# Delta rule: turned inputs and results laid out per tile in DRAM, one transfer each way in place of four

## The edit

In DRAM, the turned input and the turned result of the delta rule, which the context attention reads, become arrays of 16 tiles x 128 partitions x 4 blocks x 256 columns, in place of 512 channels x 2 sequences x 2048 tokens. One tile is then one contiguous stretch of 4 KB on each partition; before, a transfer of one block of 128 channels moved two runs of 512 bytes on each. The four loads, and the four stores, of a tile become one of 512 KB. The context attention's four loads of a tile become one likewise. The input's new layout is made on the host. SyncE's step is written as three functions and keeps its order: columns, rows, store. `pipelined(sp, STEPS, 4, step, 2)` gives the same unrolled steps and the same loop as before (6 steps ahead of the loop, 4 behind it).

```diff
-        xT_view = xT_in.rearrange("(k p) b t -> p k b t", p=P)
-        xT_out_view = xT_out.rearrange("(k p) b t -> p k b t", p=P)
+        xT_view = xT_in.rearrange("s p k n -> s p (k n)")
+        xT_out_view = xT_out.rearrange("s p k n -> s p (k n)")
...
+                def load_columns(n):
+                    wait(sp, projected, n, len(GROUPS), -len(GROUPS))
+                    sp.sem_inc(passed, 1)
+                    sp.dma_start(xT_sb[:, n.parity].rearrange("p k n -> p (k n)"), xT_view[n.slot()].rearrange("s p n -> (s p) n")).then_inc(xT_here[n.parity], 16)
+                    if isinstance(n.index, int) and n.index == 0:
+                        load_weights()
+
+                def load_rows(n):
+                    wait(sp, norm.done, n, norm.OPS, norm.SUMMED - norm.OPS)
+                    sp.sem_inc(passed, 1)
+                    sp.dma_start(x_sb[:], x_view[tokens(n)]).then_inc(x_here, 16)
+
+                def store(n):
+                    wait(sp, newT_kept, n, B, B)
+                    sp.sem_inc(passed, 1)
+                    sp.dma_start(xT_out_view[n.slot()].rearrange("s p n -> (s p) n"), newT[:].rearrange("p k b t -> p (k b t)")).then_inc(newT_stored, 16)
+                    sp.dma_start(x_out_view[tokens(n)], new[:]).then_inc(new_stored, 16)
+
                 def step(n):
-                    if n:
-                        wait(sp, projected, n, len(GROUPS), -len(GROUPS))
-                        sp.sem_inc(passed, 1)
-                        for k in range(KB):
-                            sp.dma_start(xT_sb[:, n.parity, k].rearrange("p (b t) -> p b t", b=B), xT_view[:, k, :, tokens(n)]).then_inc(xT_here[n.parity], 16)
...
-                        for k in range(KB):
-                            sp.dma_start(xT_out_view[:, k, :, tokens(t)], newT[:, k]).then_inc(newT_stored, 16)
-                        sp.dma_start(x_out_view[tokens(t)], new[:]).then_inc(new_stored, 16)
-
-                pipelined(sp, STEPS, LAG + 1, step)
+                    t1, t2, t3, t4 = n.back(1), n.back(2), n.back(3), n.back(4)
+                    if n:
+                        load_columns(n)
+                    if t2:
+                        load_rows(t2)
+                    if t4:
+                        store(t4)
+
+                pipelined(sp, STEPS, 4, step, 2)
...
-                        here(pe, xT_here, n, 16 * KB)
+                        here(pe, xT_here, n, 16)
...
-    xT = [scratch(f"xT_{k}", (D, B, S + (k == 2))) for k in range(5)]
+    xT = [scratch(f"xT_{k}", (D, B, S + (k == 2)) if k else (S // P, P, KB, B * P)) for k in range(5)]
...
-    a = {"x": i["x"], "xT": i["x"].transpose(2, 0, 1)}
+    a = {"x": i["x"], "xT": i["x"].reshape(B, S // P, P, KB, P).transpose(1, 4, 3, 0, 2).reshape(S // P, P, KB, B * P)}
```

More of the change, by code:

```diff
@@ L401, in step @@
                 def step(n):
+                    t1, t2, t3, t4 = n.back(1), n.back(2), n.back(3), n.back(4)
                     if n:
-                        wait(sp, projected, n, len(GROUPS), -len(GROUPS))
-                        sp.sem_inc(passed, 1)
-                        for k in range(KB):
-                            sp.dma_start(xT_sb[:, n.parity, k].rearrange("p (b t) -> p b t", b=B), xT_view[:, k, :, tokens(n)]).then_inc(xT_here[n.parity], 16)
-                        if isinstance(n.index, int) and n.index == 0:
-                            load_weights()
@@ L420, in _ @@
-                pipelined(sp, STEPS, LAG + 1, step)
+                        load_columns(n)
[4 more added lines that the diff above has]
+                pipelined(sp, STEPS, 4, step, 2)
                 sp.wait_ge(new_stored, 16 * STEPS)
-                sp.wait_ge(newT_stored, 16 * KB * STEPS)
+                sp.wait_ge(newT_stored, 16 * STEPS)
             @block.gpsimd
@@ L720, in keep_new @@
                     wait(act, newT_made, n, B, b + 1)
-                    wait(act, newT_stored, n, 16 * KB, 0)
+                    wait(act, newT_stored, n, 16, 0)
                     act.activation(newT[:, :, b], b_out.rearrange("p (k t) -> p k t", k=KB), ACT.Copy).then_inc(newT_kept, 1)
```

## What the kernel has to compute

```python
def _short_conv(x, w, b):
    xp = jnp.pad(x, ((0, 0), (K - 1, 0), (0, 0)))
    y = b
    for i in range(K):
        y = y + w[:, i] * xp[:, i:i + x.shape[1], :]
    return y

k = _short_conv(x @ Wk.T + bk, wk_conv, bk_conv)   # q and v alike
beta = jax.nn.sigmoid(x @ Wbeta.T + bbeta)
...
def step(S, inp):                                   # S: 16 heads of 32 x 32
    q_t, k_t, v_t, b_t = inp
    pred = jnp.einsum('bhk,bhkv->bhv', k_t, S)
    S = S + b_t[..., None, None] * (k_t[..., None] * (v_t - pred)[..., None, :])
    o_t = jnp.einsum('bhk,bhkv->bhv', q_t, S)
    return (S, o_t)
```

## Where the time went without the edit

| | before |
|---|---|
| time, median of 3 | 3096.87 us |
| the profiled execution's own time | 3098.91 us |
| its span | 3097.1 us |
| TensorE's matmul, busy | 2633.6 us (85%) |
| VectorE, busy | 2300.6 us (74%) |
| ScalarE, busy | 1370.0 us (44%) |
| VectorE busy, 377 to 895 us of the delta rule | 433.03 us of 518.00 |
| TensorE's matmul busy, the same stretch | 442.35 us of 518.00 |
| granted clock of TensorE, the same stretch | 0.94 |
| DMA engines' mean share, the same stretch | 0.13 |

### Its profile

How to read it: one execution, slowest core, us unless ns; L and a number is a source line. 1 busy time by engine, 2 the same in 40 slices (tenths; PEclk the granted TensorE clock), 3 DMA queues, 4 the chain that set the end, 5 groups by cost and what they waited for, 6 DMA issues and landing times. The chain is left out here.

```text
span 3097.1 us, 87367 instructions
## 1 busy us (share of the span) xinstructions
PE 2633.6 (85%) x35356; PEld 1859.4 (60%) x35356; DVE 2300.6 (74%) x4033; ACT 1370.0 (44%) x2496; POOL 537.4 (17%) x659
## 2 busy tenths in 40 slices
PE   7788888887887579999999948978599998968886
PEld 5566666666665457766777624444467676645664
DVE  3898978888788317777877838878487777815887
ACT  6666666655664112222222216544455556511221
POOL 2132233222331100000000000027100000002442
PEclk9899999999997689999999978989799999988888
DMA  3001111111110140111111134449512121152321
GB/s 88 10 18 31 58 31 31 31 31 58 31 31 24 57 164 27 29 55 55 54 54 54 41 127 177 177 158 338 150 44 80 55 81 55 55 171 61 102 81 55
DMA packets 229621, 234.41 MB, mean 76 GB/s; under 512 B 24112, under 2 KB 157872, under 8 KB 229296
## 3 DMA queue, kind: packets, MB, share of 16 engines
q1 hardware_dynamic: 229296, 229.70, 23.2%
HBM read 136.84 MB, written 92.81 MB: 74 GB/s over the span
## 5 line engine op out<-in xcount | busy, mean ns | idle before, releaser
L710 ACT ACTIVATE delta_product<-delta_line,delta_conv_w 128x256 f32<-128x256 f32 x576 | 247.2, 497 | 0.0
L1246 PE MATMUL ctxatt_banks<-ctxatt_xT,ctxatt_wq 128*128 128x256 f32 x1024 | 232.4, 380 | 2.9 <-ACT ctxatt_qT L1322 2.1
L1285 PE MATMUL ctxatt_banks<-ctxatt_wo,ctxatt_oT 128*128 128x512 f32 x512 | 229.3, 601 | 4.9 <-DVE ctxatt_norm_y L1391 4.9
L1246 PEld LDWEIGHTS ctxatt_banks<-ctxatt_xT,ctxatt_wq 128*128 128x128 f32 x1024 | 189.7, 190 | 28.4 <-ACT ctxatt_qT L1322 3.3
L944 DVE TENSOR_TENSOR delta_t_sys<-delta_t_sys,delta_squares 128x30 f32<-128x30 f32 (+14 forms) x480 | 175.7, 366 | 16.7
L941 DVE TENSOR_TENSOR delta_squares<-delta_t_sys 128x30 f32<-128x30 f32 (+14 forms) x480 | 172.1, 359 | 12.0
L447 POOL TENSOR_TENSOR delta_product<-delta_product 128x1024 f32<-128x1024 f32 x48 | 117.2, 2441 | 321.4 <-ACT delta_product L710 321.4
L1285 PEld LDWEIGHTS ctxatt_banks<-ctxatt_wo,ctxatt_oT 128*128 128x128 f32 x512 | 95.8, 192 | 116.0 <-issue 109.5
L2166 PE MATMUL wkv_banks<-wkv_woT,wkv_oT 128*128 128x512 f32 x256 | 131.7, 674 | 35.9 <-DVE wkv_oT L2364 35.9
L1332 ACT ACTIVATE ctxatt_probsT<-ctxatt_banks 128x512 f32<-128x512 f32 x128 | 69.4, 594 | 203.3 <-PE ctxatt_banks L1267 203.3
L702 ACT ACTIVATE delta_conv<-delta_line,delta_conv_b,delta_conv_w 128x256 f32<-128x256 f32 x192 | 111.9, 592 | 98.4 <-DVE delta_v_tok L892 98.4
(11 more groups left out here) (333 smaller groups left out, 6440.2 us busy)
## 6 DMA issues: line engine op xcount, KB each, us to landing
h<-ffn_hid SPq DMA_DIRECT2D x66, 256.0 KB, 2.0
ffn_hid<-h SPq DMA_DIRECT2D x6, 1536.0 KB, 9.9
wkv_xT<-xT SPq DMA_DIRECT2D x64, 129.0 KB, 2.9
delta_xT<-xT SPq DMA_DIRECT2D x64, 128.0 KB
delta_x<-x SPq DMA_DIRECT2D x16, 512.0 KB
xT<-delta_newT SPq DMA_DIRECT2D x64, 128.0 KB
x<-delta_new SPq DMA_DIRECT2D x16, 512.0 KB, 4.4
ctxatt_xT<-xT SPq DMA_DIRECT2D x64, 128.0 KB, 2.6
```

What stands on the lines that cost most here:

```text
L710: made = act.activation(slot(n, i)[:, j - 1, g].rearrange("p (b t) -> p b t", b=B), line[:, i, g, :, j:j + P], ACT.Copy, scale=conv_w[:, i ...
L1246: mm = pe.matmul(b_q[:, i * B * P:(i + 1) * B * P], wq[:, k, pair * P:(pair + 1) * P], xT_sb[:, n.parity, k], start=k == 0, stop=k == KB - 1)
L1285: mm = pe.matmul(b_o[:], oT[:, b, k, :], wo[:, k, :], start=k == 0, stop=k == PAIRS - 1)
```

## A guess before measuring

The prediction took the delta rule's loop to be bound by a ring of TensorE, VectorE and SyncE's issuing, VectorE's idle time limiting the gain: 30 us in 12 steps, 2 at the start, 2 at the last store, 34 us; 3063 us (3043 to 3082).

## On the chip

Run time stayed within half a per cent, down by 0.41%.

The kernel after the change takes 3085.32 us, the median of 6 runs (3078.31 to 3089.48); the kernel before took 3096.69 us beside it (6 runs). The ratio is 0.9959, with a 95% interval of 0.9943 to 0.9975: a gain of 11.4 us, which is clear of the noise and a third of what was forecast. The profiled execution took 3080.98 us, with a span of 3079.2 us; it is 17.9 us shorter than the profiled one before (3098.91 us), of which 14.3 us lie in the delta rule. The phases behind the context attention, whose code stays the same, took 1256 to 1266 us in the eight traces of this document.

What follows compares the result with a forecast made beforehand.

Steps and rivals of the forecast that it cites:

- The ring: Delta rule's loop: VectorE's sum, SyncE's issues, the load, TensorE and VectorE's prediction wait on each other; VectorE loses 42.7 us.
- The removed issue: SyncE's step in the delta rule: six fewer transfers to issue save 4 to 5 us of issue a step.
- so some 2 us come back: Delta rule's step: the larger load lands later than a small one, giving back some 2 us of the issue saved.
- 2.5 us in each of 12 steps, 30 us: Delta rule's loop: TensorE starts about 3 us earlier a step; VectorE's idle time bounds the gain to these figures.
- strongest way to a slower time: Delta rule: 1.5 MB queued at once makes the load land 1 us later in 12 steps, 3109 us; slower had chance 0.04.
- The start, the end and the context attention: Gains outside the loop steps: 2 us at the start, 2 us at the last store, nothing in the context attention.

## Afterwards

### Why the gain came out at a third of the forecast

The forecast was a gain of 34 us, to 3063 us (3043 to 3082); the kernel after took 3085.32 us, a gain of 11.4 us. The main cause: the load of the turned input stands last in SyncE's step, behind the rows' load and two stores, and making it cheaper to issue only moved its wait from SyncE's program into the DMA engines. In a loop step of the kernel before, 8.40 us of issue and 1.97 us of landing lay between the first store and TensorE's start; after the change 2.14 and 6.62 us. On the mean of nine loop steps 7.46 and 2.28 us became 2.33 and 6.20, so a step won 1.20 us of the 2.5 to 3 that were forecast. With the same transfers and the load issued ahead of the stores the kernel took 3068.3 us (ratio to before 0.9893, after the change 0.9959).

- **The ring was read rightly.** The forecast had VectorE, SyncE's issues, the load, TensorE and VectorE's wait for predictions as one ring. VectorE's waits for predictions fell by 14.0 us (42.7 to 28.7) and the delta rule ended 14.3 us earlier; with the load ahead of the stores the two numbers were 27.6 and 30.8 us, with the new layout but four transfers each way 8.5 and 9.7. With the load issued a step ahead, TensorE no longer waited for it in the loop, VectorE's waits were 14.0 us, and the kernel took 3065.59 us (ratio 0.9888). So about half of the 28.7 us that the change left could still be had, but not by making the transfers larger.
- **The removed issue was sized rightly.** 4 to 5 us of issue were to go in each step; it was 5.1 us on the mean of nine loop steps (7.46 less 2.33), and 6.3 us in the step shown (8.40 less 2.14).
- **The step that failed: "so some 2 us come back".** The forecast let the larger load land 2 us later than the small ones. The tail from the last issue to TensorE's start grew by 3.9 us on the mean (2.28 to 6.20) and by 4.65 in the step shown (1.97 to 6.62), because the landing time of 4.4 us for a 512 KB store was taken from a kernel in which the DMA engines were partly idle while SyncE issued (busy 0.78 and 0.59 in the two halves of the 10 us before TensorE's start). Handed over within 3 us, the 2 MB of a step fill the engines (0.98 for 6 us); the load, last in line, lands in 7.0 us, and the untouched store of x in 6.7. Ahead of the stores the load landed in 5.5 us, a step ahead in 4.9. The Trainium skill's page "DMA: Bandwidth & Descriptors", section "Queues, rings and completion order", says that each DMA engine takes the descriptors of a ring in order; these landing times agree.
- **2.5 us in each of 12 steps, 30 us.** Eight loop steps gave 1.35 us each, and VectorE's waits, which were nearly to close, kept 28.7 of 42.7 us. The forecast's strongest way to a slower time named the mechanism, that the load would wait for all the stores queued at once, but it had the load land later than before; the load did wait, and the net stayed a gain. That the time would fall came true for this reason: the tail grew by less than the issues shrank.
- **The start, the end and the context attention.** 2 us each were counted for the start and the last store, and nothing for the context attention. At the start TensorE began at 12.65 in place of 12.96 us, since the load's landing and not its issue decided it, and 0.4 us were left at 377 us. At the end, from the last store's issue to the context attention's first transfer, 6.81 us became 5.29. The context attention, from its first transfer to that of the next phase, gained nothing: 738.3 us before, 740.9 after.
- **Which part of the change made the gain.** Most of it the layout. With the new layout and still four transfers each way the ratio to before was 0.9962 (0.9949 to 0.9975) against 0.9959 for the whole change; from the first store to TensorE's start a loop step took 8.96 us on the mean, 9.74 before and 8.54 after the whole change. The four stores then took 1.96 us to issue in place of 2.89, the four loads 2.58 in place of 3.21 (medians of nine loop steps), and that was enough to fill the DMA engines (shares of 0.98 and more in each microsecond from 444 to 448). Merging only the loads or only the stores gave 0.9942 and 0.9950. What merging adds, by these steps 0.42 us in each, isn't resolved in the times: the intervals are 4 to 6 us wide to either side, and VectorE's waits were 34.2 us with the layout alone, between 42.7 and 28.7. Whether the shorter issues or also a faster service made the layout's share is open.
- **What the chain had been bound by.** The Trainium skill's page "Perfetto Trace Analysis", section "What "DMA-bound" means", names the DMA engines and the issuing sequencer as two different bounds. The traces of the step shown agree: before the change 8.40 us of issuing with the engines at 0.78 and 0.59, after it 2.14 us of issuing and engines at 0.98.
- **What would have given the forecast gain.** The old layout, four transfers each way, with nothing but the load moved a step ahead in SyncE's order, took 3069.96 us (ratio 0.9900, 0.9882 to 0.9917), more than twice the gain of the change.

### What to carry to other kernels

When an engine waits for a transfer, look at what stands in front of that transfer in its issuer's program before making transfers larger: here fewer and larger transfers turned most of a wait for issues into a wait in the DMA engines, as the same bytes stayed ahead of it. A load whose buffer is free early goes ahead of stores that nobody waits for. And a landing time read from a trace holds for the traffic that the DMA engines had in that trace; where a change hands over 2 MB at once, count all the bytes in front.

### What the runs showed of the hardware

- The time to issue a transfer went with the length of its runs and with what was under way. Issued at some 91 us with the DMA engines idle, four loads of 128 KB took 2.50 us in runs of 512 bytes and 1.75 us in runs of 1 KB, and one of 512 KB in runs of 4 KB took 0.33 us. In nine loop steps, behind the rows' load and the stores, they took 2.90 to 3.75, 2.44 to 3.82 and 0.35 to 0.85 us.
- With packets of 2 and 4 KB the core's DMA engines, full for 6 us, moved 336 GB/s on the mean.
- TensorE's wait cost more than itself where the clock fell. In the kernel before, after 3.16 us of idling, the eight products of beta took 3.68 us, and the granted clock of 452 to 456 us was 0.57, near the lower of its two levels (1.2 GHz). In the same step after the change, after 1.98 us, they took 1.99 us, and the clock of 449 to 451 us was 1.00 (2.4 GHz). In every one of nine loop steps of the kernel before they took 3.19 us or more; with the load a step ahead, where TensorE did not wait for it, seven steps in a row (from 319 to 682 us) took 1.97 to 1.99.
